# Host-laid patches and weights, a reciprocal by logarithm and exponential, and a merge of weights in tiles of 27 rows

## The chip, the cores and the metric

The kernel runs on one core of a Trainium2 chip. The metric is the device time of one execution in microseconds, lower is better. The median of three runs before the change is 871.82 us (870.8 to 871.98).

## The reference, cut to what matters

32 images of 128 x 128 pixels are cut into 64 patches of 256 pixels; two noisy linear layers, a gate `g * tanh(softplus(g))` and a projection turn each into a token of 128 numbers. 77 text tokens are appended, which makes N = 141 tokens a sample and T = 4512 in all. Then come four residual layers: single-head attention, a layer whose weights are merged per sample, 8-head attention, and a routed layer of 8 experts, each behind a layer norm.

```python
w_n = w + sw * (eo[:, None] * ei[None, :])      # noisy weights; ei, eo = sign * sqrt(abs)
g = patches @ w_n1.T + b_n1
x = g * tanh(softplus(g)) * (patches @ w_n2.T + b_n2)
h = concat([x @ W3.T + W3_b + positions, txt])
h = h + attention0(layernorm(h))
# merged layer: one set of weights per sample b
g   = (relu(x @ gfc1.T + gfc1_b) @ gfc2.T + gfc2_b).mean(over tokens)        # 32 x 8
W1m = W1 + einsum('be,efd->bfd', g, tv_W1)       # 32 x 512 x 128
W2m = W2 + einsum('be,edf->bdf', g, tv_W2)       # 32 x 128 x 512
h = h + layernorm(x + relu(x @ W1m.T + b1m) @ W2m.T + b2m)
h = h + attention1(layernorm(h)); h = h + experts(layernorm(h))
```

## The kernel before, in words

Each engine runs its own list of instructions; semaphores set the order between them, and all loads of the stages below go through SyncE's queue. The stream is kept transposed in `hT` (128 features by T tokens), the normed one in `xn`. PSUM has eight banks of 512 columns: `ps` (two), `ps3a` and `ps3b` (three each).

**Embedding.** SyncE loads constants, noise vectors (broadcast over partitions), images, noisy and other weights, text, and small vectors one by one. ScalarE takes Abs, Sign and Sqrt of the noise; VectorE makes the noisy weights and gathers the pixels of the images into patches (L1471). TensorE transposes patches, weights and text in 20 groups (`turn`, L857), and ScalarE copies each group out (L1270). Then four chunks of 512 tokens pass: TensorE `gate(c)` and `value(c)` (L864, two products of 512 columns each) and `project(c)` (L881); ScalarE adds the bias (L1276) and takes the exponential (L1280); VectorE takes the numerator `n = e (e + 2)` (L1507), clamps the next chunk (L1495), takes `1 / (n + 2)` by a reciprocal (L1509, L1511), adds the projected chunk to the stream (L1499), and multiplies (L1518, L1521); GpSimd has the product `g * n` (L687). TensorE's order puts `project(c)` ahead of `value(c + 2)` and behind `gate(c + 2)`.

**Meeting and first layer norm.** All five engines meet (`meet`, L410). The layer norm runs over 12 chunks of 376 tokens: TensorE centres (L625), ScalarE squares (L645), TensorE averages (L631), ScalarE takes Ln (L654) and Exp (L650), VectorE scales (L671). Attention 0 follows.

**Merge.** The eight gate values of 32 samples are laid out in `gblk`, a matrix with 8 x 32 = 256 columns, so that one product with a tile of weights gives 8 rows of the merged weights for all samples. A tile has 72 rows of partitions (8 x 8 of `tv`, 8 of the base weight), padded to 128. Products are made in fp32r: VectorE casts a tile's high part (L1609), GpSimd subtracts for the low part (L708), TensorE adds three products (L1021 to L1023). ScalarE (L1347) and VectorE (L1614) evict alternate banks of 512 columns into `w1m`, `w2m`, whose layout has each sample's weights contiguous; so the eviction writes with a step of a sample's row. SyncE loads two slots of `tvc` ahead (L509, L510).

**Merged layer.** For each sample ScalarE copies W1m to a staging tile (L1356), GpSimd copies W2m (L715); TensorE runs four products with W1m (L1040) and four with W2m (L1050); ScalarE and VectorE share the relu (L1361, L1362, L1640), VectorE adds the rest (L1645). Two staging slots, samples overlapping by one.

Of the kernel before, what the change touches and what calls it, by code (L numbers as in the profile page):

```python
# [25 lines left out]
P = 128  # L26
B, NP_, NT, D = 32, 64, 77, 128
# [35 lines left out]
FW = F + 5  # L63
# [14 lines left out]
for _name, _n in (("ident", 128), ("centre", 128), ("average", 128), ("pos", NP_), ("jmask", 8),  # L78
                  ("hmask", H), ("even", 1), ("odd", 1), ("pair", 64), ("vmask", 128), ("tmask", HT), ("dsel", NTAIL), ("rep", 72),
                  ("rank", E), ("tri", 128), ("ones", 128), ("row1", XT), ("row2", XT), ("tailrow", NG), ("region", E),  # L80
                  ("steps", CAP // M), ("before", E * E), ("which", E), ("first_of", E), ("turn", RT), ("nobody", 2 * MS)):
    CONST[_name] = (_at, _n)
    _at += _n
# [5 lines left out]
        "eps", "tmp0", "tmp1", "bqe", "bqo"]  # L89
# [6 lines left out]
MEETINGS = ["ln1", "lnf"]  # L96
# [4 lines left out]
        "gh_done", "gh_mm", "gh_sum", "mg_high", "mg_low", "mg_act", "mg_dve", "mg_mm", "turned", "turned_out", "noisy"]  # L101
# [103 lines left out]
def early_fusion(nc, x, txt, tok, attn0, ffn, attn1, moe, const, out):  # L205
    xs = nc.dram_tensor("rows_by_expert", (WHERE * M, RW), F32, kind="Internal").ap()
    yt = nc.dram_tensor("rows_by_token", (1 + 2 * HOMES + 2 * M, D), F32, kind="Internal").ap()
    with ExitStack() as ctx:
# [30 lines left out]
        arena = sb("arena", [P, B * FW + B * F], scope=early)  # L239
# [24 lines left out]
        xp = take(2 * 2048).rearrange("p (t r w c) -> p t r w c", t=2, r=16, w=8)  # L264
        xq = take(2 * 2048).rearrange("p (t w n) -> p t w n", t=2, w=8)
        xT = take(2 * 2048).rearrange("p (k n) -> p k n", k=2)
        wN = take(len(SLOT) * P).rearrange("p (s c) -> p s c", s=len(SLOT))
        wqk = take(2 * P).rearrange("p (s c) -> p s c", s=2)
        txn = take(B * D).rearrange("p (b d) -> p b d", b=B)
        sw = take(2 * 256).rearrange("p (k n) -> p k n", k=2)  # L270
        wraw = take(2 * 256).rearrange("p (k n) -> p k n", k=2)
        ei = take(2 * 256).rearrange("p (k n) -> p k n", k=2)
        ea = take(2 * 256).rearrange("p (k n) -> p k n", k=2)
# [4 lines left out]
        used[0] = 0  # L278
# [153 lines left out]
        def merged_bias(b, k):  # L432

            return w1m[:, bass.ds(b, 1), F + k]


        turns = []
        for t in range(2):
            for k in range(2):
                for half in range(2):  # L440
                    turns.append((f"x{t}", [(xq[:, t, 4 * half + i, k * P:(k + 1) * P], P) for i in range(4)],
                                  xT[:, k, t * 1024:(t + 1) * 1024].rearrange("p (q w) -> p w q", w=8)[:, 4 * half:4 * half + 4, :], P))
            for g in ((2, 0), (1, 3))[t]:
                rows = P if g < 3 else E
                turns.append(("noisy" if g == 2 else "natural", [(wN[0:rows, 4 * g + i, :], rows) for i in range(4)],
                              wT[:, 4 * g:4 * g + 4, 0:rows], rows))
        for g in range(8):
            turns.append(("text", [(txn[0:NT, 4 * g + i, :], NT) for i in range(4)],
                          hT[:, 4 * g * N:(4 * g + 4) * N].rearrange("p (b n) -> p b n", n=N)[:, :, NP_:N], NT))
        X0, X1, TEXT = range(0, 6), range(6, 12), range(12, 20)  # L450
# [5 lines left out]
        def _(sp):  # L456
            first = CONST["tri"][0]
            sp.dma_start(cst[:, 0:first], const[:, 0:first]).then_inc(S("const_in"), 16)
            for k, n in enumerate(("1", "2")):
                sp.dma_start(ei[:, k, :], tok[f"eps_in{n}"].unsqueeze(0).to_broadcast([P, 256])).then_inc(S("noise_in"), 16)  # L460
                sp.dma_start(V(f"eps_out{n}"), tok[f"eps_out{n}"].unsqueeze(1)).then_inc(S("noise_in"), 16)

            def load_images(t):

                sp.dma_start(xp[:, t].rearrange("p r w c -> p (r w c)"),
                             x[16 * t:16 * t + 16].rearrange("b o (q r) w -> (b o q) (r w)", q=8)).then_inc(S(f"x_in{t}"), 16)
            load_images(0)
            for k, n in enumerate(("1", "2")):
                sp.dma_start(sw[:, k, :], tok[f"W{n}_sw"]).then_inc(S("noisew_in"), 16)
                sp.dma_start(wraw[:, k, :], tok[f"W{n}_w"]).then_inc(S("noisew_in"), 16)  # L470
                sp.dma_start(V(f"W{n}_sb"), tok[f"W{n}_sb"].unsqueeze(1)).then_inc(S("noisew_in"), 16)
                sp.dma_start(V(f"W{n}_b"), tok[f"W{n}_b"].unsqueeze(1)).then_inc(S("noisew_in"), 16)
            load_images(1)
            nat = {"W3": tok["W3_w"], "gfc1": ffn["gfc1_w"], "proj": attn0["w_proj"], "v0": attn0["w_qkv"][256:384],
                   "Wq": attn1["Wq"], "Wk": attn1["Wk"], "Wv": attn1["Wv"], "Wp": attn1["Wp"]}
            for n, a in nat.items():
                sp.dma_start(wN[:, SLOT[n], :], a).then_inc(S("nat_in"), 16)
            for n, a in {"gfc2": ffn["gfc2_w"], "gate": moe["gate_w"], "tvg": ffn["tv_ln_g"], "tvs": ffn["tv_ln_b"]}.items():
                sp.dma_start(wN[0:E, SLOT[n], :], a).then_inc(S("nat_in"), 16)
            sp.dma_start(V("W3_b"), tok["W3_b"].unsqueeze(1)).then_inc(S("w3b_in"), 16)  # L480
            sp.dma_start(txn[0:NT, :, :], txt.rearrange("b n d -> n b d")).then_inc(S("txt_in"), 16)
            for k in range(2):
                sp.dma_start(wqk[:, k, :], attn0["w_qkv"][128 * k:128 * k + 128]).then_inc(S("vec_in"), 16)
# [1614 lines left out]
```

## Time and profile before

| | |
|---|---|
| median of three runs | 871.82 us |
| the profiled execution | 872.17 us, span 870.3 us |
| TensorE busy | 692.0 us (80%) |
| VectorE busy | 562.6 us (65%) |
| ScalarE busy | 454.4 us (52%) |
| GpSimd busy | 347.9 us (40%) |

PE is TensorE's products, PEld its weight loads, DVE VectorE, ACT ScalarE, POOL GpSimd, SP SyncE. Times are us from the span's start; in a group of instructions the mean or median of one is in ns. "x4" counts records; an fp32 product has two. "<-" behind a bracketed idle time names what ended it. The clock column is TensorE's granted clock as a share of 2.4 GHz.

### The profile page before, as it was taken

The numbers are of one execution on the slowest core, as the hardware profiler recorded it, in microseconds if no ns is written. First come the engines' busy times: TensorE is split into PE (matmuls) and PEld (weight loads), VectorE is DVE, ScalarE is ACT, GpSimd is POOL, SyncE is SP. The second block draws the span as 40 slices with busy tenths as digits, with TensorE's granted clock in tenths as the row PEclk, the third lists the DMA queues.
The fourth block names the chain that finished last, engine by engine and source line by source line (L and its number), as shares of the span: only waits on it lengthen the run. The fifth ranks groups of instructions, "written<-read, shape, count | busy, mean of one in ns | idle before, by whom it ended". The sixth has DMA issues, their size and how long they took to land.

```text
span 870.3 us, 17687 instructions
## 1 busy us (share of the span) xinstructions
PE 692.0 (80%) x5411; PEld 584.0 (67%) x5411; DVE 562.6 (65%) x1466; ACT 454.4 (52%) x1192; POOL 347.9 (40%) x568
## 2 busy tenths in 40 slices
PE   4878999899999768999998898474779877777810
PEld 2446986698899435888887777363668766676710
DVE  4855663799555684688897877563657655555624
ACT  5536436567556557677676666042346444444510
POOL 0210000388333341222454874885501444544542
PEclk9969999899999987899999999767889999899975
DMA  7100000022000899900000000001214555555628
GB/s 217 38 28 1 2 2 0 23 87 82 0 0 0 251 361 358 304 2 2 3 2 20 27 20 20 31 27 40 91 41 166 208 194 207 183 198 188 215 83 277
DMA packets 63421, 87.07 MB, mean 100 GB/s; under 512 B 8609, under 2 KB 48318, under 8 KB 63103
## 3 DMA queue, kind: packets, MB, share of 16 engines
q1 hardware_dynamic: 53791, 73.39, 25.7%
q0 software_dynamic: 5344, 10.80, 3.8%
q10 hardware_dynamic: 4224, 2.10, 0.8%
q8 instruction: 34, 0.56, 0.3%
q14 instruction: 28, 0.23, 0.1%
HBM read 24.70 MB, written 37.19 MB: 71 GB/s over the span
## 4 chain that ended last, share of the span: by engine, by line
PE 49%; DVE 16%; issue 15%; ACT 9%; POOL 3%; another core or an unknown queue 2%; DMA 2%; DVEq 2%; SPq 1%; POOLq 0%; ACTq 0%
PE ps3a L1173 3%; PE ps3a L1175 2%; PE ps L1105 2%; PE ps3b L1145 2%; PE ps3a L1174 2%; PE ps3a L1132 2%; PE ps L1040 2%; PE ps3a L1040 2%; PE ps3b L1050 2%; PE ps3a L1050 2%; DVE hT L676 2%; DVE arena L1862 2%; PE ps L1173 2%; DVE h_f L1978 2%
## 5 line engine op out<-in xcount | busy, mean ns | idle before, releaser
L826 POOL DMA_INDIRECT rows_by_token<-yrow,homei x93 | 91.5, 984 | 118.4 <-DVE yrow L1996 95.4
L1444 ACT CAST h_hi<-h_f 128x384 fp32r<-128x384 f32 x86 | 44.1, 513 | 98.7 <-DVE h_f L1978 62.5
L708 POOL TENSOR_TENSOR mg_low<-tvc,mg_high 128x256 fp32r<-128x256 f32 x64 | 46.2, 743 | 55.5 <-DVE mg_high L1609 55.5
L1393 ACT ACTIVATE arena<-ps3a,arena 128x141 f32<-128x141 f32 x192 | 55.8, 388 | 12.1 <-DVE arena L1862 9.0
L1978 DVE TENSOR_TENSOR h_f<-ps,h_s 128x384 f32<-128x384 f32 x43 | 23.9, 556 | 57.7 <-remote 29.4
L2001 DVE TENSOR_TENSOR h_lo<-h_f,h_hi 128x384 fp32r<-128x384 f32 x86 | 48.2, 560 | 17.5 <-ACT h_hi L1444 8.8
L1838 DVE RECIPROCAL arena<-ps 128x141 f32<-128x141 f32 x32 | 33.3, 1041 | 29.6 <-PE ps L1108 21.8
L1862 DVE TENSOR_REDUCE arena<-ps3a 128x2 f32<-128x282 f32 x96 | 38.7, 442 | 13.0 <-PE ps3a L1132 9.4
L1375 ACT ACTIVATE arena<-ps,vec,cst 128x141 f32<-128x141 f32 x32 | 15.1, 470 | 54.9 <-PE ps L1123 47.2
L1173 PE MATMUL ps<-x_hi,wb 128*128 128x384 f32 x62 | 23.5, 379 | 22.7 <-DVE x_lo L1963 22.4
L796 POOL DMA_INDIRECT rows_by_expert<-xn,m_at x32 | 32.9, 1028 | 20.2 <-DVE xr L1804 12.2
L796 POOL DMA_INDIRECT rows_by_expert<-xr,m_at x36 | 35.0, 972 | 11.0 <-issue 11.0
L1173 PE MATMUL ps3a<-h_hi,wb 128*128 128x384 f32 x62 | 26.9, 434 | 14.9 <-issue 12.1
L715 POOL COPY wst<-arena 128x512 f32 (+1 forms) x32 | 19.6, 613 | 44.9 <-PE ps3a L1050 22.9
L760 POOL COPY arena<-arena 128x104 f32<-128x104 f32 x32 | 8.7, 271 | 68.9 <-ACT arena L1395 68.9
L1145 PE MATMUL ps3b<-cst,arena 128*128 128x128 f32 x256 | 35.5, 285 | 0.0
L1145 PEld LDWEIGHTS ps3b<-cst,arena 128*128 128x128 f32 x256 | 31.6, 149 | 0.0
L752 POOL TENSOR_TENSOR arena<-arena,cst 128x104 f32<-128x104 f32 x32 | 11.8, 370 | 46.2 <-ACT arena L1377 45.7
L1963 DVE TENSOR_TENSOR x_lo<-ps3b,x_hi 128x384 fp32r<-128x384 f32 x43 | 23.7, 551 | 9.9 <-issue 6.0
L1978 DVE TENSOR_TENSOR h_f<-ps3a,h_s 128x384 f32<-128x384 f32 x43 | 23.7, 551 | 9.5 <-remote 5.9
L1173 PEld LDWEIGHTS ps<-x_hi,wb 128*128 128x128 f32 x62 | 12.3, 198 | 26.1 <-ACT h_s L1441 25.5
L1441 ACT ACTIVATE h_s<-ps 128x384 f32<-128x384 f32 x43 | 21.2, 493 | 16.4 <-PE ps3a L1175 9.1
(438 smaller groups left out, 2545.4 us busy)
## 6 DMA issues: line engine op xcount, KB each, us to landing
rows_by_expert<-zeros SPq DMA_DIRECT2D x1, 18915.0 KB, 59.0
wb<-wparts SPq DMA_DIRECT2D x31, 512.0 KB
wb<-wparts SPq DMA_DIRECT2D x31, 256.0 KB
xrow<-rows_by_expert SPq DMA_DIRECT2D x31, 195.0 KB
rows_by_token<-zeros SPq DMA_DIRECT2D x2, 2304.0 KB, 43.4
tvc<-in_L_ffn_tv_W_dram SPq DMA_DIRECT2D x32, 128.0 KB
ysum<-rows_by_token SPq DMA_DIRECT2D x10, 320.0 KB, 5.8
arena<-in_x_dram SPq DMA_DIRECT2D x2, 1024.0 KB, 7.3
```

Source lines behind the costliest of these rows:

```text
L708: pool.tensor_tensor(mg_low[:, s, :], tvc[:, r, s * 256:(s + 1) * 256], mg_high[:, s, :].bitcast(F32), ALU.subtract).then_inc(S("mg_low"), 1)
L796: pool.indirect_dma_start(xs[:, :], bass.IndirectOffsetOnAxis(ap=m_at[0:rows, k, i:i + 1], axis=0), buf, None, oob_is_err=True).then_inc(S ...
L826: pool.indirect_dma_start(yt[:, :], bass.IndirectOffsetOnAxis(ap=homei[:, q, s:s + 1], axis=0), yrow[:, q, s, :], None, oob_is_err=True).t ...
L1040: mm = pe.matmul(bank[2 * r + k // 2][:, (k % 2) * N:(k % 2) * N + N], wst[:, r, k * P:(k + 1) * P], sample(xn, t), start=True, stop=True, ...
L1050: mm = pe.matmul(bank[4 + q][:, 0:N], wst[:, q, F + k * P:F + (k + 1) * P], hbuf[:, q, k, :], start=k == 0, stop=k == 3)
L1145: mm = pe.transpose(bank[6 + h // 4][:, (h % 4) * P:(h % 4) * P + P], b_e[:, r, h, 0:P], ident)
L1173: pe.matmul(dst, high, xhi, start=start, stop=False)
L1393: ins = act.activation(b_e[:, q, h, :], bank[2 + i][:, (h % 2) * N:(h % 2) * N + N], ACT.Exp, bias=b_nm[:, q, h:h + 1])
L1444: act.copy(h_hi[:, s, 0:n], h_f[:, s, 0:n]).then_inc(S("h_hi"), 1)
L1862: dve.tensor_reduce(b_nm[:, q, 2 * i:2 * i + n], bank[2 + i][:, 0:n * N].rearrange("p (h n) -> p h n", h=n), AX, ALU.max, negate=True).the ...
L1978: dve.tensor_tensor(h_f[:, s, :], bank[UB_[k]][:, 0:M], h_s[:, s, :], ALU.mult).then_inc(S("prod"), 1)
L2001: dve.tensor_tensor(h_lo[:, s, :], h_f[:, s, :], h_hi[:, s, :].bitcast(F32), ALU.subtract).then_inc(S("h_lo"), 1)
```

## The change

1. **Embedding.** The host lays out patches (transposed), text (transposed), all weights (transposed), noise and vectors; the kernel loads them in place. Pixel gathering, all transposes and their copies are gone. Noise is the first load. Patches come in four loads, text in pieces of 77 numbers into `hT`. The reciprocal becomes ScalarE's `exp(-ln(n + 2))`. Gates sit in banks 0 and 1, values in 2 and 3.
2. **Layer norm.** The meeting ahead of it is gone. TensorE may centre the first two chunks early; the last projection and three small weight products run between its chunks, and six small VectorE steps move behind it.
3. **Merge.** 1024 rows of merged weights are made 12 at a time: four strips of 32 partitions, each with 3 x 9 = 27 rows in use, each product with its own bank, plain fp32, 96 columns. 86 steps in 18 sets of five. ScalarE evicts two banks of a set, VectorE two, with runs of 96 contiguous numbers. The layout now has the sample as the innermost index. Five load slots of 327 KB.
4. **Merged layer.** Staging copies read with a step of 32 numbers. GpSimd stages W1m of the first two samples once the first nine sets are out.

```diff
-            turn(X0[0:5])
-            pe.wait_ge(S("turned_out"), 5)
+            pe.wait_ge(S("noisy"), 1)
             gate(0)
-            turn(X0[5:6])
             value(0)
             gate(1)
-            turn(X1)
             value(1)
+            pe.wait_ge(S("wt_in"), 16)
+            project(0)
             gate(2)
-            project(0)
             value(2)
+            project(1)
             gate(3)
...
+            def gate_inverse(c):
+                act.wait_ge(S("tok_n"), c + 1)
...
+                act.activation(mish[:, c % 2, 3, :], mish[:, c % 2, 2, :], ACT.Ln, bias=V("two")).then_inc(S("tok_d"), 1)
+                act.wait_ge(S("tok_d"), c + 1)
+                act.activation(mish[:, c % 2, 3, :], mish[:, c % 2, 3, :], ACT.Exp, scale=-1.0).then_inc(S("tok_r"), 1)
...
             gate_exp(0)
             gate_bias(1)
+            for c in range(4):
+                gate_inverse(c)
+                if c < 3:
+                    gate_exp(c + 1)
+                if c < 2:
+                    gate_bias(c + 2)
...
-                dve.tensor_scalar(m[:, 3, :], m[:, 2, :], 2.0, None, ALU.add).then_inc(S("tok_d"), 1)
-                dve.wait_ge(S("tok_d"), c + 1)
-                dve.reciprocal(m[:, 3, :], m[:, 3, :]).then_inc(S("tok_r"), 1)
...
+            sp.dma_start(by_sample(hT)[:, :, NP_:N], text).then_inc(S("txt_in"), 16)
...
+                if t == 2 and between is not None:
+                    between()
                 if live(t, 0, NCH):
+                    if name == "ln1" and t % 3 == 0:
+                        pe.wait_ge(S("tok_h"), t // 3 + 1)
...
+            def merge(n, r, h):
+                pe.wait_ge(S(f"tv_in{r}"), n * 16 + 16)
+                for c in range(min(5, NM - 5 * (5 * n + r))):
+                    for i in range(4):
+                        mm = pe.matmul(bank[4 * h + i][:, c * NJ * B:(c + 1) * NJ * B], tvc[32 * i:32 * i + KM, r, c * P:(c + 1) * P],
+                                       gblk[32 * i:32 * i + KM, :], start=True, stop=True, skip_group_check=True)
+                mm.then_inc(S("mg_mm"), 1)
+            for s in range(SETS):
+                if s == 1:
+                    pe.wait_ge(S("bm_copied"), 1)
+                if s >= 2:
+                    pe.wait_ge(S("mg_act"), s - 1)
+                    pe.wait_ge(S("mg_dve"), s - 1)
+                merge(s // 5, s % 5, s % 2)
...
+            for s in range(SETS):
+                dve.wait_ge(S("mg_mm"), s + 1)
+                for i in range(2, 4):
+                    ins = dve.tensor_copy(*merged_out(s, i))
+                ins.then_inc(S("mg_dve"), 1)
...
+            for t in range(2):
+                pool.tensor_copy(wst[:, t, 0:F], merged_for(0, t)).then_inc(S("f_w1_first"), 1)
...
+        def merged_for(w, b):
+
+            return wrow[:, w * F:(w + 1) * F, bass.ds(b, 1)].rearrange("p f b -> p (f b)")
```

## Rows read from the trace of the kernel before

**Rows 1.** Stage windows: us, busy of each engine, granted clock, DMA, GB/s.
```profile
0.00:53.84 53.84, 32.94 (x127) 18.88 (x127) 37.22 (x54) 23.80 (x43) 6.32 (x10) 0.92 0.39 103
...
164.50:221.50 57.00, 54.36 (x384) 49.93 (x384) 53.82 (x97) 36.36 (x32) 46.25 (x64) 0.94 0.25 73
...
221.50:287.00 65.50, 63.77 (x512) 63.40 (x512) 32.00 (x96) 37.11 (x96) 19.56 (x32) 0.97 0.00 0
```

**Rows 2.** The reciprocals by line: ns min/median/max, first and last start.
```profile
L1511 DVE RECIPROCAL arena<-arena x4: 3352/3353/3353, 24.4 to 45.5; 128x512 f32<-128x512 f32 x4
```

**Rows 3.** The chain of waits, two VectorE passes: start, us, what.
```profile
43.67 0.75 DVE arena L1521
...
44.42 0.61 DVE arena L1507
```

**Rows 4.** Timeline of the embedding: start, us, instruction, [idle before].
```profile
8.08 0.63 ACT L1252 ACTIVATE arena<-arena 128x512 f32<-128x512 f32 x1 [6.11 <-DMA vec<-in_L_tok_eps_out_dram]
...
9.69 1.28 ACT L1260 ACT_TABLE_LOAD   x1
...
17.52 3.69 PE L864 MATMUL ps<-arena,wT 128*128 128x512 f32 x4 [1.12 <-ACT wT L1270]
...
30.94 1.88 PE L864 MATMUL ps<-arena,wT 128*128 128x512 f32 x4
...
37.15 0.69 ACT L1276 ACTIVATE arena<-ps3a,vec 128x512 f32<-128x512 f32 x1 [1.01 <-PE ps3a L864]
...
38.33 1.50 POOL L687 TENSOR_TENSOR arena<-arena 128x512 f32<-128x512 f32 x1 [5.39 <-DVE arena L1507]
```

**Rows 5.** The timeline of the first layer norm.
```profile
53.84 2.88 PE L625 MATMUL ps3b<-hT,cst 128*128 128x376 f32 x4 [0.90 <-DVEq L410]
...
60.67 0.80 PE L625 MATMUL ps3b<-hT,cst 128*128 128x376 f32 x2
...
73.29 0.55 DVE L671 TENSOR_TENSOR xn<-ps,wst 128x376 f32<-128x376 f32 x1 [0.46 <-ACT wst L650]
```

**Rows 6.** An idle TensorE and the window of 1 us behind it.
```profile
44.47 1.72 PE L881 MATMUL ps3a<-arena,wT 128*128 128x512 f32 x2 [1.78 <-DVE arena L1521]
...
45.00:46.00 1.00, 1.00 (x3) 0.35 (x2) 0.93 (x3) 0.00 (x0) 0.91 (x1) 0.50 0.00 0
```

**Rows 7.** DMA: two windows, and a load (us to landing).
```profile
9.00:10.00 1.00, 0.00 (x0) 0.00 (x0) 0.00 (x0) 0.92 (x4) 0.00 (x0) 1.00 1.01 338
...
21.00:23.00 2.00, 2.00 (x9) 1.20 (x8) 0.43 (x1) 1.61 (x3) 0.00 (x0) 1.00 0.87 194
...
arena<-in_L_tok_eps_in_dram SPq DMA_DIRECT2D x2, 128.0 KB, 3.6
```

**Rows 8.** The timeline of the merge: its beginning, its pace and its end.
```profile
162.68 1.28 PE L1008 MATMUL ps3b<-g,tvb 9*128 9x32 f32 x10
...
216.19 1.44 POOL L708 TENSOR_TENSOR mg_low<-tvc,mg_high 128x256 fp32r<-128x256 f32 x2 [0.23 <-DVE mg_high L1609]
...
216.23 1.21 DVE L1614 COPY arena<-ps 128x512 f32<-128x512 f32 x1
...
220.39 1.05 DVE L1614 COPY arena<-ps3b 128x512 f32<-128x512 f32 x1 [0.41 <-PE ps3b L1023]
...
222.32 2.18 PE L1040 MATMUL ps<-xn,wst 128*128 128x141 f32 x8 [1.97 <-ACT wst L1356]
```

**Rows 9.** Products on 32-row strips (timeline), and a copy by shape.
```profile
403.37 0.41 PE L1132 MATMUL ps3a<-arena 32*128 32x141 f32 x3
...
404.08 0.49 PE L1135 MATMUL ps3b<-arena 128*104 128x141 f32 x2
...
L1556 DVE COPY arena<-ps3b 128x512 f32<-128x512 f32 x8 | 5.5, 691 | 13.3 <-PE ps3b L954 13.3
```

**Rows 10.** A staging copy (timeline), and a scattered write by line.
```profile
248.48 0.61 POOL L715 COPY wst<-arena 128x512 f32 x1 [1.31 <-PE ps3b L1050]
...
L1270 ACT COPY arena<-ps3b x8: 1082/1148/1167, 13.1 to 28.4; 128x512 f32<-128x512 f32 x8
```

More of the change, by code:

```diff
@@ L202, in live, with early_fusion @@
     return not is_known(t) or 0 <= t - k < units
-def early_fusion(nc, x, txt, tok, attn0, ffn, attn1, moe, const, out):
+def early_fusion(nc, patches, text, noise, vectors, turned, spread, tok, attn0, ffn, attn1, moe, mrows, const, out):
     xs = nc.dram_tensor("rows_by_expert", (WHERE * M, RW), F32, kind="Internal").ap()
@@ L432, in merged_bias @@
         def merged_bias(b, k):
[L434 to L450, printed above, removed]
+            return bmb[:, bass.ds(b, 1), k]
         block = ctx.enter_context(nc.Block())
@@ L476, in _ @@
[L476 to L481, printed above, removed]
@@ new lines, in _ @@
+            first, noisy = CONST["tri"][0], SLOT["n1a"]
+            sp.dma_start(nz, noise).then_inc(S("noise_in"), 16)
+            sp.dma_start(swt, spread).then_inc(S("noisew_in"), 16)
+            sp.dma_start(vec[:, 0:LOADED], vectors).then_inc(S("vec_in"), 16)
+            sp.dma_start(wT[:, noisy:noisy + 4], turned[:, noisy:noisy + 4]).then_inc(S("noisew_in"), 16)
+            load_patches(0)
+            load_patches(1)
+            sp.dma_start(wT[:, 0:noisy], turned[:, 0:noisy]).then_inc(S("wt_in"), 16)
@@ L606, in row1, with ln_pe @@
             return by_sample(xn)[:, u, 0:RW]
-        def ln_pe(pe, name):
+        def ln_pe(pe, name, between=None):
             done = NCH * NORMS.index(name)
@@ L630, in body, with ln_act @@
                         pe.wait_ge(S("ln_var_read"), t + (done - 2))
-                    pe.matmul(bank[4 + q % 2][:, 0:CH], C("average"), ln_a[:, q, :], start=True, stop=True).then_inc(S("ln_var"), 1)
+                    pe.matmul(averaged(name, q), C("average"), ln_a[:, q, :], start=True, stop=True).then_inc(S("ln_var"), 1)
             for t in range(NCH + 1):
                 body(t, t % 4)
-        def ln_act(act, name):
+        def ln_act(act, name, between=None):
             done = NCH * NORMS.index(name)
@@ L640, in ln_act @@
             for t in range(NCH + 2):
+                if t == 6 and between is not None:
+                    between()
                 if live(t, 0, NCH):
@@ L653, in ln_act @@
                     act.wait_ge(S("ln_var"), t + done)
-                    act.activation(ln_a[:, q, :], bank[4 + q % 2][:, 0:CH], ACT.Ln, bias=V("eps")).then_inc(S("ln_var_read"), 1)
+                    act.activation(ln_a[:, q, :], averaged(name, q), ACT.Ln, bias=V("eps")).then_inc(S("ln_var_read"), 1)
         def ln_dve(dve, name):
@@ L1275, in gate_bias @@
                     act.wait_ge(S("tok_p"), c - 1)
-                act.activation(mish[:, c % 2, 0, :], bank[2 * (c % 2)], ACT.Identity, bias=V("b1n")).then_inc(S("tok_gb"), 1)
+                act.activation(mish[:, c % 2, 0, :], bank[c % 2], ACT.Identity, bias=V("b1n")).then_inc(S("tok_gb"), 1)
             def gate_exp(c):
@@ L1617, in merge @@
-            def merge(w, n, last=False):
-                for r in range(2):
-                    following = (n, 1) if r == 0 else (n + 1, 0)
-                    for s in range(4):
-                        if not (last and r == 1):
-                            high(*following, s)
-                        if s % 2 == 1:
-                            take(w, n, r, s)
-            for s in range(4):
-                high(0, 0, s)
-            for w in range(2):
-                with dve.Fori(4 * w, 4 * w + 4 - w) as n:
-                    merge(w, n)
```

417 lines of the change are left out of this document (176 added, 241 removed).

## The prediction

> **What bounds the kernel now.** I read the stage windows first. Two stretches are rewritten by the change: the patch embedding with its weights and first layer norm (0 to 73.84 us), and the merge of the expert weights (164.5 to 221.5). The layer that uses the merged weights (221.5 to 287) changes only in how its weights are fetched, and the 583 us behind it are the same code [rows 1]. So the saving is the sum of two stages, since the stages are in a row: each waits for all of the one before.
>
> Embedding, by the chain of waits and the timeline: weights are ready late (the first activation starts at 8.08, when a small load queued behind others has landed; the first patch product at 17.52, after transposes), then four chunks of 512 tokens pass, and reciprocals start 7.03 us apart ((45.5 - 24.4) / 3) [rows 2, 4]. VectorE is the bound: 3.35 us of each period is the reciprocal, the other 3.6 five passes of 0.6 to 0.75 [rows 2, 3]. Behind that all engines meet, and the layer norm runs at about 1.26 us a chunk (60.67, fifth centring, to 73.84, end of the last scaling: 13.2 us) [rows 5].
>
> Merge, by the timeline: GpSimd makes the low halves of the weights, 1.44 us for two tiles, and needs VectorE's high halves first; VectorE also takes every second eviction at 1.1 to 1.2 us. The two share the period; TensorE spends three products on each tile [rows 8]. 64 tiles in the 57 us of the stage are 1.78 for two [rows 1].
>
> **The embedding, step by step.**
> *Start.* The noise vectors become the first load, and TensorE waits for one VectorE result, not for 24 transposes and their evictions. The load lands at about 3.3 (estimated: issued at 0.7, and 2.6, as it stands first, where its like of 128 KB took 3.6 behind another [rows 7]). Abs, Sign, table load 1.28, Sqrt and a product over 262 columns (half of the 0.63 for 512 each, some 0.4) make 2.9; four scalings of 128 columns at 0.27 and the sum over 512 at 0.7 make 1.8 (estimated from the 0.75 of 512 columns [rows 3]). Weights ready: 8.1 us, not 17.5 [rows 4]. Behind them the patches: 1.2 MB up to the first chunk at 338 GB/s is 3.6 us, landed by 7 [rows 7].
> *First chunk.* The first product of 512 columns took 3.69 us in the slow clock against 1.88 later [rows 4]. So gate, value and gate run 8.1 to about 16; bias 0.69, logarithm and exponential 0.65 each, then VectorE's two passes 1.45: first result at 19.6.
> *Period.* The reciprocal goes from VectorE (3.35) to ScalarE as Ln and Exp (1.3). VectorE then has 3.2 us a chunk, ScalarE 2.6, TensorE 4.3 (1.72 + 1.72 + 0.86). None is the bound: the order is. The result of chunk c lets the projection go (0.86), behind which stands the gate product of c+2 (1.87 with its fill), whose bias (0.69) stands on ScalarE ahead of Ln and Exp of c+1 (1.35), behind which are VectorE's two passes (1.45). With 0.1 of semaphores: 6.3 us [rows 3, 4]. So removing 3.35 us of reciprocal and adding 1.3 shortens the period by only 0.7: the wait moves to this loop. Results at 19.6, 25.9, 32.3. The last chunk has no gate ahead of it: pass 0.65, GpSimd's product 1.5, passes 1.5: 36.1 [rows 3, 4].
> *End.* The two first centrings are done while waiting; the last projection and addition end at 37.9, three small products and the next two chunks put the fifth centring at 40.5, and 13.2 us from there [rows 5], and 0.5 for three evictions now inside the norm: 54.2 with the fast clock.
> *Clock.* In each period TensorE now stands idle for 2 us. Before, it sat idle for 1.78 us ahead of 44.47, and the granted clock was at 0.50 (1.2 GHz) in 45 to 46 [rows 6]. The transposes that fill such gaps are gone. I count one such fall: projection and gate at half the clock, 2.6 us. Bounds: 0 and 8 (every gap, and the norm begun slow, as 2.88 us for two centrings shows in before [rows 5]). The Trainium skill ("TensorE: Matmul & The Clock Gate", part 1) says the same of idle TensorE, as its default state is the throttled one.
> End of the norm 56.8 against 73.84: 17.0 saved. What ran ahead of the meeting now comes behind (0.65 for two queries of attention that no longer start early; six tiny VectorE steps lie in its wait): **16.4 us**. Bounds 11 and 20.
>
> *Text.* It is now loaded as 4096 pieces of 308 B, before as 2464 of 512 B; these moved at 194 GB/s, 2.6 ns a piece over all queues [rows 7]. 3.7 MB stand ahead (11 us at 338 GB/s). At the price per piece it lands at 25 us; the norm asks for it at 33. Covered by 8 us; twice the price per piece would use it up. The skill ("DMA: Bandwidth & Descriptors", specifications) puts full rate at pieces of 512 B and more, with read-modify-write below; by that rule the text could land near 36, which is the second rival. No row here has a stream of 308 B pieces.
>
> **The merge, step by step.** High and low parts are gone (VectorE 64 casts, GpSimd 64 subtractions, 384 products, the zero fills). Instead 86 steps of four plain fp32 products with 27 rows each, on four 32-row strips of the array, into four banks; five steps are a set, evicted by two copies of 480 columns on each of ScalarE and VectorE.
> *TensorE.* Eight products of 32 rows by 141 columns took 0.71 us (403.37 to 404.08), so four strips run side by side in 0.24 [rows 9]. At 96 columns between 0.16 (columns) and 0.24: 0.8 to 1.2 us a set, 0.9 taken.
> *Evictions.* VectorE copied 512 columns in runs of 128 in 0.69: 480 give 0.65, two back to back 1.25 [rows 9]. They are written in runs of 96, so the 1.1 us for 512 scattered columns [rows 8] no longer holds. Bounds 1.25 and 2.2 a set; I take 1.3, as the runs are like the 0.69 row. VectorE's copies are the bound; products and copies alternate between bank halves, (1.25 + 0.9 + 0.3) / 2 = 1.2, so they don't add.
> *Supply.* 327 KB a set in 1.3 us is 252 GB/s, under the 338 of [rows 7]; five sets are loaded ahead, during attention.
> *Sum.* TensorE begins at 163.96, when the bias products end (162.68 + 1.28) [rows 8]. Two slow sets at about 1.8 and the third bring VectorE to its third set at 169.2; 15 sets at 1.3 and a last short one of 0.4: 189.1. The next stage's TensorE started at 222.32 after the last eviction at 221.44, behind a staging copy. Now GpSimd has staged the first two samples during the second half, so it starts at 189.2: 33.1 saved. The four products of the first sample took 2.18 us there, behind 1.97 idle, where the later pace of 1.92 a sample (0.61 + 1.31) leaves 0.96 for them [rows 8, 10]: with a gap below 1 us the clock holds, which is 1.2 for each of the first two samples; I take 1.4 in all. **34.5 us**, bounds 16 (2.2 a set) and 38.
>
> **The staging copies** now read the merged weights with a step of 128 B. ScalarE is busy 37.11 of 65.5 us, GpSimd 19.56 [rows 1]. The nearest row is a ScalarE copy that writes with a step of 32 B: 1.148 against 0.63 for a packed pass of as many [rows 4, 10]. At that price 32 copies add 16.6 us on each engine: ScalarE 53.7 of 65.5, GpSimd 36.2. Both stay under TensorE's 63.77 [rows 1]; GpSimd stands idle 1.31 us before each copy [rows 10]. Cost 0; bounds 0 and the third rival. [...]
>
> **Sum.** The profiled execution took 872.17 us with a span of 870.3; the median of three runs is 871.82, the same within 0.04%. 872.2 - 16.4 - 34.5 = 821.3; less 0.4 for the median: 821.
>
> **Rivals.**
> 1. The clock falls at every gap and evictions cost more. For it: the row of 45 to 46 [rows 6]; against: a fall needs the idle time to come again each period. Head 11, merge 29: 832.
> 2. The text is late. Norm starts 3 us later, and the weights queued behind it 2: 826.
> 3. Strips take turns. Then 344 products at 0.16 are 55 us, the merge of before: saved 3, not 34.5: 852. Against: 0.71 us for eight [rows 9].
> 4. Slower: the strided staging copies become the bound of the merged layer. It has 32 samples at 1.93; ScalarE's 1.16 a sample (37.11 / 32) hold 0.54 beside the copy [rows 1]. It eats 51 us from (51 / 32 + 1.93 - 0.54) = 3.0 us a copy on. The dearest row per element is the reciprocal, 3.35 for 512 [rows 2]: at that price 32 x 1.96 = 63 us more: 884. Against: 1.148 is the price of the nearest strided row.
> 5. The reordered loop is shorter than I count (ScalarE and VectorE overlap, clock holds): head 20, merge 36: 816.
>
> **Numbers.** Forecast (815 to 827) 0.55; rival 1 0.15, rival 2 0.07, rival 3 0.04, rival 4 0.03, rival 5 0.12; the rest 0.04. Range 811 to 834. A measurement tells 0.2% from no change: faster 0.96, same 0.01, slower 0.03.
>
> **What would show it.** Embedding: first patch product at 8 us; Ln and Exp of 512 columns at 0.65 on ScalarE; results 6.3 us apart, and idle TensorE before each projection released by VectorE; last scaling of the first norm at 55 to 57. Merge: VectorE copies of 480 columns at 0.65 back to back, sets 1.3 apart; four strips' products starting together; first product of the merged layer some 50 us earlier than 222.3. Merged layer: still 1.93 a sample, staging copies under 1.2. Wrong if a set takes over 1.6 us, if TensorE in the merged layer waits for staging, or if results come 5 us apart or less.

## The result, and the profile after

The changed kernel takes 835.0 us (median of 9 runs, 829.1 to 837.8) against 871.9 for the kernel before on the same chip (10 runs, 869.6 to 875.0): ratio 0.9575, 95% interval 0.955 to 0.960. Forecast were 821 us, range 811 to 834. So 36.9 us came where 51 were expected. The profiled execution took 838.2 us, span 836.1. (Ratios here take undisturbed runs alone.)

I go through it by stages, at places where both kernels run the same instruction.

| us from the start | before | after | saved so far |
|---|---|---|---|
| first norm, last scaling begins | 73.29 | 53.94 | 19.35 |
| expert gate's second product begins | 161.75 | 143.06 | 18.69 |
| merged layer, first product begins | 222.32 | 183.38 | 38.94 |
| merged layer, last product begins | 284.97 | 245.78 | 39.19 |
| end of the span | 870.3 | 836.1 | 34.2 |

The embedding gave a little more than forecast (18.7 for 16.4), the merge with the start of the layer behind it 20.5 in place of 34.5, and 5 us got lost behind the merged layer.

The embedding, from the timeline of the kernel after (start, us, instruction, [idle before and its releaser]):

```profile
8.32 1.19 PE L813 MATMUL ps<-arena,wT 128*128 128x512 f32 x1 [8.32 <-DMA arena<-patches]
...
16.25 0.71 ACT L1220 ACTIVATE arena<-arena,vec 128x512 f32<-128x512 f32 x1
16.99 0.63 ACT L1222 ACTIVATE arena<-arena 128x512 f32<-128x512 f32 x1
...
18.45 0.75 DVE L1448 SCALAR_TENSOR_TENSOR arena<-ps3a,vec,arena 128x512 f32<-128x512 f32 x1
19.35 1.10 PE L831 MATMUL ps3a<-arena,wT 128*128 128x512 f32 x2 [2.01 <-DVE arena L1448]
...
24.99 0.75 DVE L1448 SCALAR_TENSOR_TENSOR arena<-ps3a,vec,arena 128x512 f32<-128x512 f32 x1
...
31.46 0.75 DVE L1448 SCALAR_TENSOR_TENSOR arena<-ps3a,vec,arena 128x512 f32<-128x512 f32 x1
...
35.41 0.75 DVE L1448 SCALAR_TENSOR_TENSOR arena<-ps3a,vec,arena 128x512 f32<-128x512 f32 x1
...
53.94 0.55 DVE L646 TENSOR_TENSOR xn<-ps,wst 128x376 f32<-128x376 f32 x1 [0.46 <-ACT wst L625]
...
hT<-text SPq DMA_DIRECT2D x1, 1232.0 KB, 14.0
```

L1448 is the pass that gives a chunk's result. Its ends are 19.2, 25.7, 32.2 and 36.2 (forecast 19.6, 25.9, 32.3, 36.1), the period is 6.5, and TensorE stands idle for 2 us before each of the first three projections (L831), released by that pass: the loop that the forecast described. The logarithm and the exponential (L1220, L1222) take 1.34. The last row is the load of the text: issued at 7.67, it landed 14.0 us later, at about 21.7.

The merge and what follows: TensorE's two pauses ahead of it, then stage windows (window: length, busy us of TensorE, its weight loads, VectorE, ScalarE, GpSimd; granted clock, DMA share, GB/s), then VectorE's evictions:

```profile
143.06 0.23 PE L952 MATMUL ps3a<-ghm,wT 128*8 128x32 f32 x2 [1.07 <-DVE ghm L1510]
143.83 0.40 PE L954 MATMUL ps3b<-g,cst 9*128 9x32 f32 x2 [0.55 <-DVE g L1516]
...
144.00:147.00 3.00, 3.00 (x52) 3.00 (x55) 0.89 (x3) 0.00 (x0) 0.00 (x0) 0.72 0.00 0
147.00:151.00 4.00, 4.00 (x81) 4.00 (x81) 2.44 (x4) 2.04 (x4) 0.00 (x0) 0.50 0.32 93
151.00:184.00 33.00, 31.69 (x584) 31.48 (x581) 18.65 (x32) 15.59 (x32) 2.66 (x3) 0.50 0.42 120
184.00:187.00 3.00, 3.00 (x17) 3.00 (x17) 0.64 (x3) 1.28 (x3) 1.47 (x2) 0.62 0.00 0
187.00:191.00 4.00, 4.00 (x35) 4.00 (x34) 2.15 (x7) 3.57 (x7) 2.15 (x2) 1.00 0.03 6
183.38:247.80 64.42, 63.51 (x512) 63.12 (x512) 32.02 (x96) 51.44 (x94) 36.14 (x32) 0.98 0.00 0
...
151.87 1.22 DVE L1527 COPY arena<-ps3a 128x480 f32<-128x480 f32 x2 [0.91 <-PE ps3a L965]
154.00 1.22 DVE L1527 COPY arena<-ps3b 128x480 f32<-128x480 f32 x2 [0.91 <-PE ps3b L965]
...
183.38 2.22 PE L987 MATMUL ps<-xn,wst 128*128 128x141 f32 x8 [1.31 <-ACT arena L1285]
```

Read the clock column first. It is at 0.50, that is 1.2 GHz, from 147 to 184, though TensorE is busy without a break up to 182 (the 1.31 us of idle time stand ahead of 183.38). A set takes 2.13 us (151.87 to 154.00), and VectorE waits 0.91 us before each for TensorE. In the kernel before, the same stage stood at 0.94 on average [rows 1], but that average hides a stretch:

```profile
165.00:171.00 6.00, 5.27 (x25) 5.30 (x26) 3.56 (x6) 2.06 (x2) 4.90 (x7) 0.50 0.17 49
```

The clock fell there too, behind the same pauses of 1.07 and 0.55 us, and came back about 5 us after the products over 128 rows had begun (165.73); from 171 on it was 1.00. In the changed kernel it rose only after the merged layer's products over 128 rows had begun (0.62 in 184 to 187, then 1.00).

The merged layer is as long as before (62.4 us from its first product to its last, 62.65 before; its clock of 0.98 stands beside the 0.97 of [rows 1]), although ScalarE is now busy for 51.4 us in it, not 37.1. The staging copies by shape (count, busy, mean ns, idle before):

```profile
L685 POOL COPY wst<-arena 128x512 f32 x30 | 34.1, 1136 | 25.5 <-PE ps3a L997 14.0 <-PE ps3b L997 11.4
L1295 ACT COPY wst<-arena 128x512 f32 x28 | 31.9, 1139 | 0.0
```

GpSimd's copy took 0.61 before [rows 10]. Both prices are those of the strided row that the forecast took (1.148), and both are hidden.

### The profile page after: what moved, and what is told of

It is laid out like the page before. It is cut to its first block, busy times and chain, and to the rows that moved or that the text cites. A ratio compares the mean times of both kernels' runs of the same rounds, so it can differ in the third digit from the quotient of the medians.

```text
span 836.1 us, 17403 instructions
## 1 busy us (share of the span) xinstructions
PE 667.1 (80%) x5635; PEld 566.5 (68%) x5635; DVE 512.5 (61%) x1393; ACT 442.6 (53%) x1176; POOL 317.3 (38%) x505
## 4 chain that ended last, share of the span: by engine, by line
PE 50%; DVE 16%; ACT 11%; issue 9%; another core or an unknown queue 6%; POOL 4%; DMA 2%; DVEq 1%; SPq 1%; ACTq 0%; POOLq 0%
PE ps L1052 3%; PE ps3b L1092 2%; PE ps L965 2%; PE ps3a L1079 2%; PE ps L987 2%; PE ps3a L1120 2%; PE ps3a L987 2%; PE ps3b L997 2%; PE ps3a L997 2%; DVE h_f L1875 2%; DVE hT L651 2%; PE ps3a L1122 2%; PE ps3a L1121 2%; DVE arena L1759 2%
## 5 line engine op out<-in xcount | busy, mean ns | idle before, releaser
L685 POOL COPY wst<-arena 128x512 f32 (+1 forms) x32 | 36.1, 1131 | 40.8 <-DVE arena L1527 15.3
L1735 DVE RECIPROCAL arena<-ps 128x141 f32<-128x141 f32 x32 | 33.3, 1041 | 29.4 <-PE ps L1055 21.7
L1759 DVE TENSOR_REDUCE arena<-ps3a 128x2 f32<-128x282 f32 x96 | 38.7, 442 | 13.0 <-PE ps3a L1079 9.6
L766 POOL DMA_INDIRECT rows_by_expert<-xn,m_at x32 | 32.9, 1029 | 17.7 <-DVE xr L1701 9.8
L965 PE MATMUL ps3a<-gblk,tvc 27*128 27x96 f32 x262 | 36.2, 414 | 0.0
L965 PEld LDWEIGHTS ps3a<-gblk,tvc 27*128 27x128 f32 x262 | 35.2, 310 | 0.0
L1380 ACT ACTIVATE h_s<-ps 128x384 f32<-128x384 f32 x43 | 21.2, 493 | 25.7 <-remote 21.6
L1120 PEld LDWEIGHTS ps<-x_hi,wb 128*128 128x128 f32 x62 | 12.9, 208 | 32.1 <-ACT h_s L1380 26.8
L1295 ACT COPY wst<-arena 128x512 f32 (+1 forms) x30 | 34.2, 1138 | 0.0
```

Of the source, the lines that this page charges most:

```text
L685: pool.tensor_copy(wst[:, r, F:2 * F], merged_for(1, t)).then_inc(S("f_w2"), 1)
L766: pool.indirect_dma_start(xs[:, :], bass.IndirectOffsetOnAxis(ap=m_at[0:rows, k, i:i + 1], axis=0), buf, None, oob_is_err=True).then_inc(S ...
L965: mm = pe.matmul(bank[4 * h + i][:, c * NJ * B:(c + 1) * NJ * B], tvc[32 * i:32 * i + KM, r, c * P:(c + 1) * P], gblk[32 * i:32 * i + KM, ...
L1120: pe.matmul(dst, high, xhi, start=start, stop=False)
L1295: act.copy(wst[:, r, 0:F], merged_for(0, t)).then_inc(S("f_w1"), 1)
L1759: dve.tensor_reduce(b_nm[:, q, 2 * i:2 * i + n], bank[2 + i][:, 0:n * N].rearrange("p (h n) -> p h n", h=n), AX, ALU.max, negate=True).the ...
```

## The experiments

All edits are made to the changed kernel. The open question after the traces: why did the clock stay at 1.2 GHz in a stage in which TensorE never rests?

**e1: the same products over all 128 rows**

```
-  tvc[32 * i:32 * i + KM, r, c * P:(c + 1) * P], gblk[32 * i:32 * i + KM, :]
+  tvc[:, r, c * P:(c + 1) * P], gblk[:, :]
```

> Edit: each of the four merge products of a step reads all 128 rows of tvc and gblk in place of its own 27-row strip (so the merged weights are not the reference's); nothing else changes. In the changed kernel the strip products ran at a granted clock of 0.50 from 146.6 to 186, four of them in 0.425 us. Theory A (it is the strip products that do not lift or hold the clock): with full-height products the clock returns to 1.00 within the merge, as in the kernel before, where it rose some 6 us after its full-height products began. Products of one step no longer run beside one another: 4 x 96 columns x 4 passes, some 0.64 us a step at 2.4 GHz and 1.28 at 1.2 GHz, so a set of five steps takes 6.4 us at first and 3.2 us after the rise. Rival B (the short, 96-column products or the idle time of 3 us ahead of the merge are what counts): the clock stays 0.50 and sets stay near 6.4 us all the way. The whole run is slower than the changed kernel in either case (3.2 - 2.1 = 1.1 us x 18 sets, some +20 us, under A; +75 under B).

Measured: 881.7 us (two runs). Stage windows of e1; its first such product began at 146.66:

```profile
146.70:150.00 3.30, 3.30 (x17) 3.30 (x16) 0.44 (x1) 0.00 (x0) 0.00 (x0) 0.50 0.00 0
150.00:154.00 4.00, 4.00 (x25) 4.00 (x24) 0.00 (x0) 0.00 (x0) 0.00 (x0) 0.63 0.00 0
154.00:158.00 4.00, 4.00 (x38) 4.00 (x37) 1.22 (x2) 1.02 (x2) 0.00 (x0) 1.00 0.31 86
158.00:226.00 68.00, 68.00 (x611) 68.00 (x611) 18.47 (x31) 15.43 (x31) 2.08 (x2) 1.00 0.21 59
```

The clock fell here too, but came back within 8 us and stayed. TensorE is as busy as in the changed kernel and the products have the same 96 columns; what differs is the rows, and with them that the products run one after another and not four at a time (this run does not tell these two apart). So A holds for the clock and B falls. The price was put too low: a set took 4.47 us at 1.00 (VectorE's evictions at 167.81 and 172.28), not 3.2, and the whole run is 47 us above the changed kernel's 835, not 20. A product took 0.22 us, not the 0.16 of its 96 columns, with the weight loads of 128 columns busy throughout (68.00 of 68.00). It is no way out: the stage grew to 81 us (146.66 to the merged layer's first product at 227.53).

**e2: eight dummy products ahead of the merge**

```
+            for k in range(8):
+                pe.matmul(bank[7][:, 0:GB], W("gfc1"), chunk(xn, k, GB), start=True, stop=True)
             pe.wait_ge(S("gblk_ready"), 1)
```

> Edit: eight dummy full-height fp32 products of 564/2 = 282..512 columns each go to an unused bank on TensorE between the bias product and the first strip product, so that the idle gaps of 141.8 to 145 are partly filled and TensorE enters the merge busy. Theory A (strip products do not hold the clock): the fall comes later by about the length of the dummy products, at 2 to 6 us into the merge, and the clock is 0.50 from there; the set stays 2.1 us and the whole time is within 3 us of the changed kernel's 835. Rival C (the fall was caused by the gap ahead, and once low the clock is only not lifted): the clock stays 1.00 through the merge, a set takes some 1.25 to 1.3 us by the evictions, and the merge ends some 14 us earlier: about 821 us.

Measured: 829.2 us (825.5 to 838.7), ratio to the kernel before 0.955 (0.945 to 0.964), in time not to be told from the changed kernel; the trace carries the verdict. Stage windows of e2, with dummies from 146.4 and strip products from 151.9, then two rows of the strips:

```profile
144.00:147.00 3.00, 2.39 (x15) 2.09 (x16) 1.22 (x6) 0.00 (x0) 0.00 (x0) 0.85 0.00 0
147.00:150.00 3.00, 3.00 (x9) 2.22 (x8) 0.00 (x0) 0.00 (x0) 0.00 (x0) 0.58 0.00 0
150.00:152.00 2.00, 2.00 (x13) 1.33 (x11) 0.00 (x0) 0.00 (x0) 0.00 (x0) 1.00 0.00 0
152.00:176.00 24.00, 21.68 (x688) 20.44 (x688) 18.80 (x32) 16.33 (x32) 2.08 (x2) 1.00 0.61 181
...
152.45 0.28 PE L967 MATMUL ps<-gblk,tvc 27*128 27x96 f32 x2
152.46 0.28 PE L967 MATMUL ps3a<-gblk,tvc 27*128 27x96 f32 x2
```

I had expected the strips to let the clock fall a few microseconds in. They did not: it fell at about 146, behind the same gaps and ahead of the dummies, the dummies over 128 rows brought it back, and all 344 strip products ran at 2.4 GHz. Records of four banks start within 0.02 us of each other (152.45, 152.46) and the next four 0.11 later: the strips run beside one another. The merge took 25.8 us from its first product to the merged layer's, not 38.4; 5.5 of the 12.6 us gained went into the dummies. So the strips did not lose a high clock here, nor lift a low one in the changed kernel, and the fall is due to what stands before them.

**e5: three dummies where the gaps are**

```
+            for k in range(2):
+                pe.matmul(bank[7][:, 0:GB], W("gfc1"), chunk(xn, k, GB), start=True, stop=True)
             pe.wait_ge(S("gh_sum"), B // 2)
...
+            pe.matmul(bank[7][:, 0:GB], W("gfc1"), chunk(xn, 0, GB), start=True, stop=True)
             pe.wait_ge(S("g9_ready"), 2)
```

> Edit: three dummy full-height fp32 products of 282 columns (0.47 us each) on TensorE into an unused bank, two ahead of the wait for the gate's hidden sums and one ahead of the wait for g9, so that TensorE's gaps of 1.07 and 0.55 us before the merge are filled; nothing in the merge changes. Theory C (the clock fell because of those gaps, and the 27-row strip products, which held 1.00 through the merge in the run with eight dummies but did not lift it in 36 us at 0.50, keep the level at which they find the clock): clock 1.00 from 144 to 175, first strip product still at 145.0, 1.375 us a set, the merged layer's first product at 145.0 + 25.8 = 170.8 in place of 183.4, and the time 12.6 us below the changed kernel's run beside it. Rival (the fall comes from the small products of the gate and bias, 32 columns, or from the strips' first sets, and the eight long dummies had only lifted it again): the clock falls again at 147 to 150 and the merge keeps 2.13 us a set; no gain.

Measured: 822.0 us (819.3 to 833.2), ratio 0.940 (0.935 to 0.944). The unaltered changed kernel beside it (e7) took 836.4, 14.5 us more. Between their two traces lie 16.5 us: 9.4 in the merge (29.3 us from its first product to the merged layer's, not 38.7), bought with three products of 0.47 us that compute nothing; 2.0 ahead of the merge and 5.0 behind the merged layer, where the code of the two is the same; more on that below. Stage windows of e5, and one row of its timeline:

```profile
145.00:147.50 2.50, 2.39 (x18) 1.55 (x17) 1.22 (x5) 0.00 (x0) 0.00 (x0) 1.00 0.00 0
147.50:168.00 20.50, 17.88 (x561) 16.74 (x560) 15.77 (x27) 13.26 (x26) 2.11 (x2) 1.00 0.69 202
168.00:177.00 9.00, 7.51 (x132) 7.30 (x133) 5.22 (x10) 4.37 (x10) 0.18 (x1) 0.53 0.06 23
...
168.23 0.35 PE L968 MATMUL ps3b<-gblk,tvc 27*128 27x96 f32 x2 [0.79 <-issue]
```

With the gaps filled the clock holds into the merge, although the small products of gate and bias stand there as before: the rival falls. At 168.23 TensorE had stood idle for 0.79 us, the longest pause of this merge, and within about 0.3 us the clock fell once more and stayed low to the merged layer; behind a pause of 0.49 at 158.50 it had held. "Strips keep the level" is thus shown only for strips without such a pause; that the pause is the cause is read from this one fall. The expected 12.6 us became 9.4 by it. What made the pause is open. The trace names no releaser, and it was not a late load: the pause lies inside a set, where TensorE waits for no semaphore, and the load for the next set, issued at 162.16, had landed after 3.4 us.

**e9: four dummies in the middle of the merge**

```
+                if s == 5:
+                    for k in range(4):
+                        pe.matmul(bank[4][:, 0:480], W("gfc1"), xn[:, 480 * k:480 * k + 480], start=True, stop=True)
                 merge(s // 5, s % 5, s % 2)
```

> Edit: four full-height dummy products of 480 columns on TensorE, written to the bank that the sixth set then overwrites, ahead of that set alone; the gaps before the merge stay unfilled. Theory C (strip products keep the level that they find): sets 0 to 4 run at 0.50 in 2.13 us each, the dummies take 0.8 us x 2 x 4 = 6.4 us at 1.2 GHz or somewhat less if the clock rises within them, and from about their end to the end of the merge it is 1.00 with sets of 1.375 us: merge from its first product to the merged layer's first about 5 x 2.13 + 6 + 13 x 1.375 + 0.7 = 35 to 36 us against 38.4 in the changed kernel, and the time 1 to 3 us below it. Rival D (strips themselves let the clock fall, and eight dummies only put it off beyond 24 us; or the dummies lift nothing since strips surround them): 0.50 to the end, merge 38.4 + 6.4 = 44.8 us and the time about 6 us above the changed kernel.

Stage windows of e9, and its dummies:

```profile
146.00:154.00 8.00, 8.00 (x152) 7.92 (x146) 4.61 (x8) 3.79 (x8) 0.00 (x0) 0.50 0.52 138
154.00:158.00 4.00, 4.00 (x6) 1.85 (x6) 1.22 (x2) 1.02 (x2) 0.00 (x0) 0.50 0.45 138
158.00:160.00 2.00, 2.00 (x24) 0.97 (x26) 0.00 (x0) 0.00 (x0) 0.00 (x0) 1.00 0.00 0
160.00:177.00 17.00, 15.11 (x474) 14.13 (x472) 13.39 (x23) 11.72 (x24) 2.12 (x2) 1.00 0.53 157
...
154.09 5.40 PE L976 MATMUL ps3a<-xn,wT 128*128 128x480 f32 x8
```

Both halves of theory C in one trace: strips at 0.50 for over eight microseconds, the clock back at 158, 4 us into the dummies, and strips at 1.00 from there. First strip product to the merged layer's first product: 34.7 us (143.51 to 178.16), expected 35 to 36. The whole time, 828.9 us, is a ratio of 0.960 (0.954 to 0.966) on another chip, not to be told from the changed kernel's 0.9575; the 1 to 3 us expected lie inside that.

**e3: gate products ahead of the projections**

```
+            gate(2)
             project(0)
-            gate(2)
             value(2)
+            gate(3)
             project(1)
-            gate(3)
             value(3)
```

> Edit: on TensorE gate(2) goes ahead of project(0) and gate(3) ahead of project(1). Theory (the embedding's period of 6.5 us is a loop through project, gate, bias, log/exponential and the two VectorE passes; TensorE's 1.9 us idle ahead of each project is the wait for the second pass): with the gate product issued early the period falls to 4.5 to 5.5 us for the chunks 2 and 3, and the start of layer norm 1's last scaling (53.94 in the changed kernel) comes 2 to 4 us earlier. Rival (VectorE and ScalarE are full in that stretch and the loop is only one of several equal limits): less than 0.7 us.

Rows of e3's timeline:

```profile
19.24 0.75 DVE L1448 SCALAR_TENSOR_TENSOR arena<-ps3a,vec,arena 128x512 f32<-128x512 f32 x1
20.04 1.13 PE L831 MATMUL ps3a<-arena,wT 128*128 128x512 f32 x2 [0.21 <-DVE arena L1448]
...
22.92 0.75 DVE L1448 SCALAR_TENSOR_TENSOR arena<-ps3a,vec,arena 128x512 f32<-128x512 f32 x1
...
27.43 0.75 DVE L1448 SCALAR_TENSOR_TENSOR arena<-ps3a,vec,arena 128x512 f32<-128x512 f32 x1
...
31.03 0.75 DVE L1448 SCALAR_TENSOR_TENSOR arena<-ps3a,vec,arena 128x512 f32<-128x512 f32 x1
...
49.08 0.55 DVE L646 TENSOR_TENSOR xn<-ps,wst 128x376 f32<-128x376 f32 x1 [0.46 <-ACT wst L625]
```

The results stand 3.7, 4.5 and 3.6 us apart, not 6.5, 6.5 and 4.0, and the last scaling begins 4.9 us earlier: 5.2 from the period and 0.5 behind it, less 0.8 because the first result came later. So the loop was the bound, no engine. Ratio to the kernel before 0.941 (0.931 to 0.952), with runs from 816 to 840; the trace carries this verdict.

**e4 and e8: the reciprocal back on VectorE, behind and ahead of the next chunk's clamp**

```
 e4:  tok_n(c), clamp(c + 1), to_stream(c - 1), add 2, reciprocal, product, result
 e8:  tok_n(c), add 2, reciprocal, clamp(c + 1), to_stream(c - 1), product, result
```

> Edit: only the reciprocal goes back to VectorE (an add of 2 and a reciprocal, ahead of the wait for GpSimd's product) in place of ScalarE's log and exponential. Theory (the period is set by a loop, and VectorE with the reciprocal of 3.35 us has about 6.8 us of work a period): the last scaling starts 1.5 to 3 us later than 53.94. Rival (the reciprocal was the bound of this stage before, and its removal gave most of the gain): VectorE's pass now follows the reciprocal in each chunk, 3.35 + 0.4 - 1.34 = 2.4 us a chunk, 8 to 10 us in all.

> Edit: the reciprocal on VectorE as in e4, but ahead of the clamp of the next chunk instead of behind it. Theory (in e4 it was not the 3.35 us that cost 21 us but its place: behind the clamp, which waits for the loop's bias, the reciprocal joined the loop of project, gate, bias, clamp, reciprocal, result, 12 us a chunk): ahead of the clamp VectorE is full with 0.69 + 0.42 + 3.35 + 0.43 + 0.75 + 0.69 + 0.75 = 7.1 us a chunk, results near 19.6, 26.7, 33.8, 40.9 and the last scaling of layer norm 1 at 59 to 61 in place of 53.9 (75.2 in e4). Rival (the reciprocal's time is paid in full wherever it stands): it stays at 70 or above.

Measured: e4 853.8 us (853.0 to 854.9), ratio 0.979 (0.972 to 0.987), last scaling of the first norm at 75.20; e8 840.9 (824.3 to 844.1), last scaling at 60.08, both read from their traces. A chunk of e4:

```profile
28.09 0.43 DVE L1421 TENSOR_SCALAR arena<-arena 128x512 f32<-128x512 f32 x1 [5.08 <-ACT arena L1210]
...
29.55 3.35 DVE L1441 RECIPROCAL arena<-arena 128x512 f32<-128x512 f32 x1
...
33.73 0.75 DVE L1447 SCALAR_TENSOR_TENSOR arena<-ps3a,vec,arena 128x512 f32<-128x512 f32 x1
```

Both expectations for e4 were too small: it costs 21.3 us. VectorE waits 5.08 us for the bias (L1210) before its clamp (L1421), with the reciprocal queued behind it, and a period is 12 us or more (results at 21.67, 33.73, 46.42); TensorE, idle for 5 us a chunk, also lost its clock (0.67 from 20 to 40). I had left out, for VectorE, what stands behind a waiting instruction. Ahead of the clamp the same reciprocal costs 6.1 us (60.08 for 53.94), and VectorE has no idle time: results at 19.21, 25.97, 32.87 and 39.27, some 6.7 apart. Of the 6.1, 3.9 had come by the last result; the rest lies behind it, where TensorE stood idle for 3.17 us ahead of the last projection and the granted clock was 0.50 from 39 to 45.

**e6: e5 and e3 together; e7: the changed kernel again**

> Edit: the three dummies of e5 and the gate products ahead of the projections as in e3. If both act independently, the embedding gives 4.9 us (last scaling of layer norm 1 at 49.1 in place of 53.9, as in e3) and the merge 12.6: the merged layer starts at 166 and the time is about 17.5 us below the changed kernel's run beside it. Rival: the routed stage gives part of it back, as it seems to in the changed kernel.

> The changed kernel once more, unaltered, as the base for e5 and e6 and as a second sample of the part behind the merged layer, which took 590.3 us in its profiled run and 585.4 in the kernel before. Theory W (that part wanders from run to run with the stretches of low clock in the routed stage, and the change has no part in it): its length comes out between 583 and 591, and the median over runs gives a tail nearer to 585 to 588. Rival (the change makes the tail longer, for instance by an earlier start of transfers): 590 again, and all runs of the changed kernel within 1 us of it.

Measured on one chip: before 872.8, e7 836.4 (830.8 to 839.5), e5 822.0, e6 818.7 us (814.0 to 827.4), ratio 0.936 (0.932 to 0.941). e6 is 17.7 us below the changed kernel, where 17.5 were expected, and has the lowest median of the study, though its interval overlaps e5's. In its trace the merge takes 25.8 us and the merged layer begins at 165.69. A stage window and the pace of its evictions:

```profile
140.00:164.00 24.00, 21.84 (x689) 20.60 (x688) 19.28 (x33) 16.33 (x32) 2.10 (x2) 1.00 0.61 181
...
147.06 1.22 DVE L1530 COPY arena<-ps3a 128x480 f32<-128x480 f32 x2 [0.40 <-PE ps3a L968]
...
149.81 1.22 DVE L1530 COPY arena<-ps3a 128x480 f32<-128x480 f32 x2 [0.40 <-PE ps3a L968]
```

At 2.4 GHz two sets take 2.75 us (147.06 to 149.81), 1.375 each, of which VectorE copies 1.2: what the forecast had (1.3) for a merge at that clock.

For the 5 us lost behind the merged layer I compared the routed stage, whose code no edit touches, in all traces: from the first product on a loaded expert weight to the last. Windows of before, after, e5 and e7 in this order:

```profile
656.00:827.00 171.00, 136.28 (x735) 122.53 (x735) 103.39 (x275) 82.11 (x183) 80.86 (x82) 0.93 0.57 199
```

```profile
615.50:795.00 179.50, 140.84 (x735) 128.23 (x734) 104.50 (x275) 82.81 (x184) 79.87 (x82) 0.89 0.53 189
```

```profile
608.20:777.10 168.90, 135.87 (x735) 121.09 (x734) 103.34 (x274) 82.05 (x183) 80.55 (x82) 0.94 0.58 201
```

```profile
619.60:792.20 172.60, 136.59 (x735) 122.93 (x734) 103.46 (x274) 81.94 (x182) 80.71 (x82) 0.93 0.56 197
```

The same kernel once takes 179.5 us at a clock of 0.89 and once 172.6 at 0.93. Over the eleven traces the stage lies between 169 and 179 us, and the three longest (after, e1, e3: 178 to 179) have the three lowest clocks (0.89, 0.89, 0.90). From the merged layer's last product to the end it is 585.3 us before, 590.3 after, 585.8 in e7, 580.8 in e5, and over the ten traces with the change 580.8 to 594.9. So theory W holds in its main part: the profiled run of the changed kernel was a long one. What it is that lets the clock fall at different places in each run stays open. The wander is not confined to that stage: e7 also had a fall in attention (0.73 in 58 to 69, where the first profile has 1.00) and came to the gate's second product at 147.5, not 143.1.

## Why the prediction was off

- **Embedding, start, period, results:** right. Patches at 8.3 (8.1), results within 0.4 us, the loop named (e3 breaks it and gains 4.9). That the reciprocal was not simply worth its length is shown by e4 and e8: 21.3 and 6.1 us for the same instruction in two places.
- **Embedding, clock:** one fall was counted at 2.6 us on top of 54.2. One fall came (window 34.0 to 36.0 at 0.50), and the scaling ended at 54.5. e9 has the same embedding and no fall (1.00 from 18 to 53): 16.6 us from its first result pass to its last and 18.0 from there to its last scaling, where the changed kernel has 17.0 and 18.5. So the fall cost 0.9 us where it lay, and 1.7 in e7, where it came between the results (18.3 us); the 2.6 was too much, and the 54.2 for the fast clock was right within 0.6. Net 18.7 saved, inside the bounds.
- **Text landing, staging copies:** right, both hidden. The text landed at 21.7, not at 25 and not near the 36 of the second rival, which the prediction takes from a rule on short pieces: here the measurement decides, and 4096 pieces of 308 B were no slower than forecast. The merged layer's pace is unchanged with copies of 1.14 us (its upper price is that of rival 4, where the paragraph on it says the third).
- **Merge, TensorE: this step failed.** "0.8 to 1.2 us a set, 0.9 taken", after "two slow sets at about 1.8". The rows for it [rows 9] and the clock of the stage before [rows 1] were both of work that had the fast clock. The width was right: 1.06 a set at 2.4 GHz (half of 2.13). That the clock would come back after two sets was carried over from products over 128 rows. It never came, so TensorE at 2.13 was the bound for all 17.2 sets, not the copies at 1.3. Of 34.5 us forecast 14.0 are missing: 12.9 up to the merged layer's first product, for which the slow sets account ((2.13 - 1.375) x 17.2 = 13.0), and 1.2 at the start of the merged layer, where 1.4 were taken and 0.25 came, as its first product met the low clock again (2.22 us, before 2.18). The forecast had a clock term for the embedding and for the merged layer's start and none for this stage, and no rival with TensorE slow throughout; the nearest bound, 16 us, was put down to evictions. With what was measured in this term alone the sum is 872.2 - 16.4 - 20.5 = 835.3. That this meets the median of 835.0 so closely is partly luck: the 2.3 us more from the embedding and the 5 us lost behind the merged layer in the profiled run are not in it.
- **Merge, "with a gap below 1 us the clock holds":** not borne out as it stands. In e5 the clock fell within about 0.3 us of a pause of 0.79, in the changed kernel behind pauses of 1.07 and 0.55.
- **"Wrong if a set takes over 1.6 us"** was the test that caught it.
- **Rivals:** 1 came nearest in time (832) with the wrong mechanism in the merge; 3 and 4 are excluded by four strips starting together (e2) and by the unchanged pace.
- **Range:** its upper end of 834 was below what the merge's own bound gives (872.2 - 16.4 - 16 = 839.8). And it had nothing for the 583 us of unchanged code behind, where the same kernel wanders by several microseconds.

## What to carry to other kernels

Before a stage of small or partial-height products, look at the granted clock that they will find, not only at how busy they keep the engine: two idle spots of 1.07 and 0.55 us in front made a stage of 26 us one of 38, and three useless products of 0.47 us took 9 to 12.6 us of that back (e5, e6). Read the clock in short windows: the stage's average of 0.94 in the kernel before hid the six microseconds at 0.50 that gave the warning. When an operation is moved between engines, draw the loop through the queues, with what stands behind each waiting instruction: the same reciprocal cost 6 or 21 us by its place. And compare stages between traces, not ends: a part that nobody changed can move by as much as the term in question.

## What the hardware showed that I had not expected

- Products of 27 rows on four strips of the array, back to back and with TensorE busy throughout, ran at a granted clock of 0.50 for 35 us (147 to 182), while 128-row products of the same 96 columns, one after another, brought it to 1.00 within 8 us (e1), and 480-column ones within 4 (e9). The Trainium skill ("TensorE: Matmul & The Clock Gate", part 1) has the throttled state as the default of an idle TensorE; here it was kept by an engine that was not idle.
- The same strips kept 1.00 for 24 us when they found it (e2, e6).
- At 1.00 a set of five steps takes TensorE 1.06 us on four strips (half of the 2.13 at 0.50) and 4.47 us over 128 rows (e1).
- A copy that reads with a step of 128 B took 1.14 us for 512 elements on ScalarE and 1.14 on GpSimd, against 0.61 for GpSimd's contiguous one [rows 10].
